# A spectral and binary convolution layer on one core: DVE's high part as an addition with a zero in PSUM, and ACT's spectrum copy behind the norms

## Chip, cores and metric

One core of a Trainium2 chip. The metric is the time of the kernel on the device in microseconds (us). Engines: PE (TensorE), DVE (VectorE), ACT (ScalarE), POOL (GpSimd), SP (SyncE, which here only issues DMAs).

## What is computed

The input x has 16 images of 32 channels of 256 x 256 in fp32. Layer 0 normalizes x over groups of two channels, takes a discrete Hartley transform, mixes the channels with a weight for each of 64 x 64 frequencies, transforms back, adds a bias and x. Layer 1 normalizes again, takes signs, convolves 3 x 3 with binary weights, applies a batch norm and a relu, and adds.

```python
x = x + _L0_conv_ref(_gn(x), L0_conv_weight, L0_conv_bias)
x = x + _L1_conv_ref(_gn(x), L1_conv_weight, L1_conv_gamma, L1_conv_beta, L1_conv_running_mean, L1_conv_running_var)
```

The change lies in the first part: the group norm of x and its transform.

## The kernel before

Four stages run one after the other, each in a block of its own: `weight_stage` (the weights split into two fp16 parts), `forward_stage` (norm and transform of x, the stage of this change), `mix_stage` (channel mixing) and `inverse_stage` (transform back, layer 1, output). Instructions are issued in the order in which each engine's function writes them; semaphores tie the engines.

The forward stage works in units of 8 channels of one image, 4 units an image, 64 in all. `pipeline` (line 216) calls each engine's `step` once per unit and 7 times more to drain. In a step, `at(n)` is the unit n steps back and `there(n)` says whether there is one. Two images (8 steps) make one pass; the first and the last pass are written out, the six between are a hardware loop (`Fori`, line 239) with a back jump after each pass. For unit u the parts are:

- step u: DVE takes the moments of x (`moments_of`, eight `bn_stats`, line 344), subtracts means (`means_of`), PE averages over the partitions twice (line 514), and DVE forms `total` (line 366).
- step u + 1: POOL computes `rstd` by a power (line 422) and `shift` (line 424). ACT normalizes x in place (`norm`, line 453, four instructions of 128x1024). Then the fp16 high part `g_hi` is made: two of the 8 channels by DVE (`high`, line 374, `HI_DVE = 2`), six by ACT (line 466, two instructions).
- step u + 2: POOL subtracts, g_lo = x - g_hi (`split`, line 433, two halves of 128x2048), and PE transforms along the rows (`over_h`, line 528, two halves of 48 matmuls; each waits for its half of g_lo).
- step u + 3: ACT copies the result out of PSUM (`y_high`, line 472, two halves), DVE subtracts for the low part (`y_low`, line 379). After the last unit of an image DVE negates parts of it (`negate`, line 386, four instructions).
- step u + 6: PE transforms along the columns (`over_w`, line 542).
- step u + 7: ACT copies the spectrum out of PSUM (`s_high`, line 479), DVE makes its low part (`s_low`, line 392, which waits for s_high), and after an image's last unit ACT issues four stores (line 488).

The order within a step is what the change touches. DVE: moments_of, y_low twice, means_of, negate, s_low, high, scale_of (`total`). POOL: scale_of, split. PE: average, over_h half 0, average, over_h half 1, over_w. ACT as printed below, in `step` of the scalar block. POOL's scale_of waits for DVE's `total`; split waits for `hi_dve` and `hi_act`, the two makers of g_hi. PSUM holds y_ps, s_ps, st_ps (the averages) and dev_ps, which DVE alone writes and reads.

Of the kernel before, what the change touches and what calls it, by code (L numbers as in the profile page):

```python
# [32 lines left out]
ALU = mybir.AluOpType  # L33
# [216 lines left out]
def forward_stage(nc, x, spec, consts, mean_x, xin, load_weights):  # L250
# [8 lines left out]
    with ExitStack() as ctx:  # L259
        sb = lambda n, s, d=F32: ctx.enter_context(nc.sbuf_tensor(n, s, d))  # L260
        ps = lambda n, s: ctx.enter_context(nc.psum_tensor(n, s, F32))
        sem = lambda n: ctx.enter_context(nc.semaphore(n))
# [3 lines left out]
        g_hi = sb("g_hi", [128, 2, UC, 512], F16)  # L266
# [4 lines left out]
        NG = UC // 2  # L271
# [8 lines left out]
        y_ps = [ps(f"y_ps{i}", [128, 4, 256]) for i in range(2)]  # L280
        s_ps = [ps(f"s_ps{i}", [128, 5, V]) for i in range(2)]
        st_ps = ps("st_ps", [128, 2, NG])
        dev_ps = ps("dev_ps", [128, 2, NG])
        consts_in = sem("consts_in")
        x_in = [[sem(f"x_in{k}{h}") for h in range(2)] for k in range(UNITS)]
        chain = sem("chain")
        moments, averaged, devs = sem("moments"), sem("averaged"), sem("devs")
        rooted, scaled, set_up = sem("rooted"), sem("scaled"), sem("set_up")
        normed_by, g_done, hi_act, hi_dve, lo_pool = (sem(n) for n in ("normed_by", "g_done", "hi_act", "hi_dve", "lo_pool"))
        dft_h, y_hi, y_lo, negated = sem("dft_h"), sem("y_hi"), sem("y_lo"), sem("negated")  # L290
        dft_w, s_hi, s_lo, stored = sem("dft_w"), sem("s_hi"), sem("s_lo"), [sem(f"stored{i}") for i in range(2)]
        HI_DVE = 2
# [3 lines left out]
        NORM, SPLIT, OVER_H, OVER_W = 1, 2, 2, 6  # L296
# [8 lines left out]
        def y_of(i, l, k, half_unit):  # L305
            c0 = k * UC + 4 * half_unit
            return y1[:, i, l, :, :, 1:3, :, c0:c0 + 4].rearrange("p h i s t c -> p (h i) (s t) c")

        def units_before(j, i, k):
            return (2 * j + i) * UNITS + k  # L310

        with nc.Block() as block:
# [23 lines left out]
            @block.vector  # L336
            def _(dve):
                def moments_of(j, i, k):

                    n = units_before(j, i, k)  # L340
                    for c in range(UC):
                        if c % 4 == 0:
                            dve.wait_ge(x_in[k][c // 4], 16 * (2 * j + i + 1))
                        ins = nc.vector.bn_stats(st[:, c, :], xin[:, k, c, :])  # L344
                    ins.then_inc(chain, 1)
                    dve.wait_ge(chain, n * CHAIN + 1)
                    nc.vector.memset(tick[:, :], 0.0)
                    for g in range(NG):
                        ins = nc.vector.bn_aggr(mv[:, g, :], st[:, 2 * g:2 * g + 2, :])  # L349
                    ins.then_inc(moments, 1)  # L350

                def means_of(j, i, k):
                    n = units_before(j, i, k)
                    dve.wait_ge(averaged, 2 * n + 1)
                    nc.vector.tensor_tensor(dev[:, :], mv[:, :, 0], st_ps[:, 0, :], ALU.subtract)
                    nc.vector.tensor_tensor(dev_ps[:, 0, :], mv[:, :, 0], st_ps[:, 0, :], ALU.subtract).then_inc(chain, 1)
                    nc.vector.tensor_scalar(minus_mean[:, k, :], st_ps[:, 0, :], -1.0, None, ALU.mult)
                    nc.vector.tensor_copy(mean_x[:, 2 * j + i, k * NG:(k + 1) * NG], st_ps[:, 0, :])
                    dve.wait_ge(chain, n * CHAIN + 2)
                    nc.vector.tensor_tensor(dev_ps[:, 1, :], dev_ps[:, 0, :], dev[:, :], ALU.mult).then_inc(chain, 1)  # L360
                    dve.wait_ge(chain, n * CHAIN + 3)
                    nc.vector.tensor_tensor(dev[:, :], dev_ps[:, 1, :], mv[:, :, 1], ALU.add).then_inc(devs, 1)

                def scale_of(j, i, k):
                    dve.wait_ge(averaged, 2 * units_before(j, i, k) + 2)
                    nc.vector.tensor_scalar(total[:, k, :], st_ps[:, 1, :], EPS_GN, None, ALU.add).then_inc(normed_by, 1)

                def high(j, i, k, wait):

                    n = units_before(j, i, k)  # L370
                    dve.wait_ge(g_done, 2 * n + 1)
                    if wait:
                        dve.wait_ge(dft_h, 2 * n - 3)
                    nc.vector.tensor_copy(g_hi[:, k % 2, 0:HI_DVE, :], xin[:, k, 0:HI_DVE, :]).then_inc(hi_dve, 1)  # L374

                def y_low(j, i, k, half_unit):
                    dve.wait_ge(y_hi, 2 * units_before(j, i, k) + half_unit + 1)
                    hi, lo = (y_of(i, l, k, half_unit) for l in range(2))
                    nc.vector.tensor_tensor(lo, y_in(half_unit), hi, ALU.subtract).then_inc(y_lo, 1)

                def negate(j, i, l):

                    dve.wait_ge(y_lo, 2 * UNITS * (2 * j + i + 1))
                    for h in range(2):
                        neg, pos = (y1[:, i, l, h, :, s, :, :].rearrange("p i t c -> p i (t c)") for s in (0, 2))
                        ins = nc.vector.tensor_scalar(neg, pos, -1.0, None, ALU.mult)
                    ins.then_inc(negated, 1)

                def s_low(j, i, k):
                    p0, p1 = CH[k]  # L390
                    dve.wait_ge(s_hi, units_before(j, i, k) + 1)
                    nc.vector.scalar_tensor_tensor(out=so[:, i, 1, p0:p1, :], in0=s_ps[k % 2][:, 0:p1 - p0, :], scalar=S_SCALE,
                                                   in1=so[:, i, 0, p0:p1, :], op0=ALU.mult, op1=ALU.subtract).then_inc(s_lo, 1)

                def step(at, there):
                    if there(0):
                        moments_of(*at(0))
                    if there(OVER_H + 1):
                        y_low(*at(OVER_H + 1), 0)
                        y_low(*at(OVER_H + 1), 1)  # L400
                    if there(0):
                        means_of(*at(0))
                    if there(OVER_H + 1) and at(OVER_H + 1)[2] == UNITS - 1:
                        for l in range(2):
                            negate(*at(OVER_H + 1)[:2], l)
                    if there(OVER_W + 1):
                        s_low(*at(OVER_W + 1))
                    if there(NORM):
                        high(*at(NORM), wait=there(NORM + 2))
                    if there(0):  # L410
                        scale_of(*at(0))

                dve.sem_inc(s_lo, 2)
                run(dve, step)

            @block.gpsimd
# [30 lines left out]
            def _(act):  # L447
                def norm(j, i, k):

                    act.wait_ge(scaled, units_before(j, i, k) + 1)  # L450
                    for g in range(NG):
                        c = slice(2 * g, 2 * g + 2)
                        ins = nc.scalar.activation(xin[:, k, c, :], xin[:, k, c, :], ACT.Identity,  # L453
                                                   bias=shift[:, k, g:g + 1], scale=rstd[:, k, g:g + 1])
                        if g % 2:
                            ins.then_inc(g_done, 1)

                def high(j, i, k, wait):

                    n = units_before(j, i, k)  # L460
                    for h in range(2):
                        c = slice(4 * h + HI_DVE * (1 - h), 4 * h + 4)
                        act.wait_ge(g_done, 2 * n + h + 1)
                        if wait:
                            act.wait_ge(dft_h, 2 * n - 3 + h)
                        nc.scalar.copy(g_hi[:, k % 2, c, :], xin[:, k, c, :]).then_inc(hi_act, 1)  # L466
# [7 lines left out]
                def s_high(j, i, k):  # L474
                    p0, p1 = CH[k]
                    act.wait_ge(dft_w, units_before(j, i, k) + 1)
                    if k == 0:
                        act.wait_ge(stored[i], 64 * (j + 1))
                    nc.scalar.mul(so[:, i, 0, p0:p1, :], s_ps[k % 2][:, 0:p1 - p0, :], S_SCALE).then_inc(s_hi, 1)
# [11 lines left out]
                def step(at, there):  # L491
                    if there(OVER_H + 1):
                        y_high(*at(OVER_H + 1), 0, wait=there(OVER_H + 1 + 2 * UNITS))
                    if there(OVER_W + 1):
                        s_high(*at(OVER_W + 1))
                    if there(OVER_H + 1):
                        y_high(*at(OVER_H + 1), 1, wait=False)
                    if there(NORM):
                        norm(*at(NORM))
                        high(*at(NORM), wait=there(NORM + 2))  # L500
                    if there(OVER_W + 1) and at(OVER_W + 1)[2] == UNITS - 1:
                        store(*at(OVER_W + 1)[:2])
# [753 lines left out]
```

## Time and profile before

| | us |
|---|---|
| median of 3 runs | 2135.49 |
| lowest, highest | 2127.04, 2141.31 |
| profiled execution | 2131.22 |
| its span in the trace | 2129.3 |

Over the span PE is busy 69%, DVE 81%, ACT 61%, POOL 35%. The forward stage ends near 835 us. "Idle before, releaser" is the time in which the engine stood still ahead of an instruction, and the instruction whose semaphore ended that. A row of a timeline may merge several instructions of one kind (x2, x4); its second number is then their time together. The granted clock is TensorE's, as a share of full speed.

### The profile page before, as it was taken

The page shows a single profiled execution, that of the slowest core. Times are in us where ns is not written, and L with a number is a line of the kernel's source. Part 1 is how long each engine was busy: PE and PEld are TensorE (multiplying, and loading weights), DVE is VectorE, ACT ScalarE, POOL GpSimd, SP SyncE. Part 2 cuts the span into 40 slices and gives each one's busy share as a digit, 9 for nine tenths or more (in the row PEclk, how much of TensorE's full clock was granted, in tenths as well). Part 3 has the DMA queues.
Part 4 walks back from the last instruction along what each step waited for, and adds up shares of the span by engine and source line. Part 5 has one row for each costly group of instructions (what it writes and reads, how often), then busy time and mean ns, then how long its engine had stood idle before and what let it go on. Part 6 is the DMA issues. An engine that isn't in the chain of part 4 may idle for free. (4 is left out here: it accounts for less than half of the span.)

```text
span 2129.3 us, 63342 instructions
## 1 busy us (share of the span) xinstructions
PE 1469.3 (69%) x25430; PEld 1064.6 (50%) x25430; DVE 1715.1 (81%) x2817; ACT 1298.3 (61%) x1187; POOL 746.1 (35%) x308
## 2 busy tenths in 40 slices
PE   0046766766667664444878888788888878788886
PEld 0046665656656664434875444444444444444442
DVE  7699988989889992111438999899898989989996
ACT  1577868778787882111226667576666666666765
POOL 0078877888788883000002220121120121121000
PEclk9987767777777877555888999999999999999998
DMA  7976656556565657787239999999999999999999
GB/s 316 362 253 206 218 193 210 190 190 220 190 216 189 220 165 236 219 292 253 72 137 214 316 321 312 308 319 314 297 320 304 322 305 308 320 294 326 325 334 281
DMA packets 193971, 552.99 MB, mean 260 GB/s; under 512 B 34720, under 2 KB 69664, under 8 KB 157856
## 3 DMA queue, kind: packets, MB, share of 16 engines
q1 hardware_dynamic: 164000, 405.61, 61.1%
q10 hardware_dynamic: 29696, 143.31, 19.2%
q8 instruction: 223, 3.65, 0.7%
q14 instruction: 52, 0.43, 0.1%
HBM read 346.56 MB, written 168.96 MB: 242 GB/s over the span
## 5 line engine op out<-in xcount | busy, mean ns | idle before, releaser
L433 POOL TENSOR_TENSOR g_lo<-x_or_w,g_hi 128x2048 f16<-128x2048 f32 x128 | 519.6, 4081 | 0.7 <-DVE g_hi L374 0.6
L1161 PE MATMUL c_ps<-whole,taps 128*32 128x512 bf16 x3120 | 416.4, 397 | 99.0 <-DMA split<-whole 93.7
L1161 PE MATMUL c_ps<-split,taps 128*32 128x512 bf16 (+2 forms) x3168 | 417.4, 390 | 0.0
L1023 DVE SCALAR_TENSOR_TENSOR y<-w_ps,out_scale,y 128x512 f32<-128x512 f32 x512 | 359.1, 738 | 60.3 <-PE w_ps L1133 54.2
L977 POOL TENSOR_TENSOR zin<-z_raw,nothing 128x1024 f16<-128x1024 f16 (+1 forms) x45 | 150.9, 3381 | 708.8 <-DMA z_raw<-zfreq 708.8
L1075 ACT ACTIVATE whole<-y,cut_now 128x2048 bf16<-128x2048 f32 x128 | 256.7, 2005 | 232.4 <-DVE y L1023 165.9
L1081 ACT ACTIVATE act_out<-c_ps,bn_shift,inv 128x1024 f32<-128x1024 f32 x256 | 305.7, 1195 | 92.8 <-PE c_ps L1161 64.0
L1030 DVE SCALAR_TENSOR_TENSOR y<-act_out,cols,y 128x1024 f32<-128x1024 f32 x256 | 342.7, 1339 | 22.8 <-ACT act_out L1081 14.1
L528 PE MATMUL y_ps<-bh,g_hi 128*128 128x68 f16 x4096 | 292.0, 222 | 95.9 <-POOL g_lo L433 65.5
L528 PEld LDWEIGHTS y_ps<-bh,g_hi 128*128 128x128 f16 x4096 | 274.8, 116 | 106.3 <-POOL g_lo L433 70.8
L1133 PE MATMUL w_ps<-iw,zrow 128*128 128x256 f16 (+1 forms) x2048 | 295.6, 286 | 38.8 <-issue 25.5
L344 DVE BATCH_NORM_STATS2 st<-x_or_w 128x6 f32<-128x512 f32 x512 | 309.2, 672 | 10.1 <-DMA x_or_w<-x 10.1
L453 ACT ACTIVATE x_or_w<-x_or_w,shift,rstd 128x1024 f32<-128x1024 f32 x256 | 297.0, 1239 | 20.9 <-POOL shift L424 20.9
L528 PE MATMUL y_ps<-bh,g_lo 128*128 128x68 f16 x2048 | 286.8, 222 | 0.0
L1161 PEld LDWEIGHTS c_ps<-whole,taps 128*32 128x32 bf16 x3120 | 140.6, 98 | 280.1 <-issue 135.2
L1133 PEld LDWEIGHTS w_ps<-iw,zrow 128*128 128x128 f16 (+1 forms) x2048 | 183.2, 101 | 167.1 <-issue 82.6
L528 PEld LDWEIGHTS y_ps<-bh,g_lo 128*128 128x128 f16 x2048 | 237.6, 118 | 0.0
L466 ACT CAST g_hi<-x_or_w 128x1024 f16<-128x1024 f32 (+1 forms) x128 | 181.5, 1469 | 0.0
L514 PE MATMUL st_ps<-mv,avg 128*128 128x4 f32 x128 | 29.5, 301 | 210.6 <-DVE mv L349 194.3
L1119 PE MATMUL h_ps<-ih,zin 128*64 128x256 f16 x1952 | 131.4, 278 | 43.9 <-DVE zrow L1004 29.1
L1161 PEld LDWEIGHTS c_ps<-split,taps 128*32 128x32 bf16 (+1 forms) x3168 | 151.3, 98 | 20.6 <-issue 13.5
L666 PE MATMUL t_ps<-s,x_or_w 128*32 128x32 f16 (+1 forms) x4288 | 80.9, 248 | 107.6 <-issue 88.8
(79 smaller groups left out, 1899.9 us busy)
## 6 DMA issues: line engine op xcount, KB each, us to landing
x_or_w<-x SPq DMA_DIRECT2D x128, 1024.0 KB, 5.3
y<-x SPq DMA_DIRECT2D x512, 256.0 KB, 6.6
out<-y ACTq DMA_DIRECT2D x512, 256.0 KB, 6.6
x_or_w<-w_pairs SPq DMA_DIRECT2D x64, 512.0 KB, 7.1
split<-whole SPq DMA_DIRECT2D x96, 258.0 KB, 8.4
s<-spec SPq DMA_DIRECT2D x64, 260.0 KB, 4.5
wt<-w SPq DMA_DIRECT2D x8, 2048.0 KB, 22.6
w_pairs<-w_piece SPq DMA_DIRECT2D x16, 1024.0 KB, 3.9
```

The source lines that it names most:

```text
L344: ins = nc.vector.bn_stats(st[:, c, :], xin[:, k, c, :])
L433: nc.gpsimd.tensor_tensor(g_lo[:, k % 2, half_of(h), :], xin[:, k, half_of(h), :], g_hi[:, k % 2, half_of(h), :], ALU.subtract).then_inc(l ...
L453: ins = nc.scalar.activation(xin[:, k, c, :], xin[:, k, c, :], ACT.Identity, bias=shift[:, k, g:g + 1], scale=rstd[:, k, g:g + 1])
L466: nc.scalar.copy(g_hi[:, k % 2, c, :], xin[:, k, c, :]).then_inc(hi_act, 1)
L528: ins = nc.tensor.matmul(y_ps[half_unit][:, c, FN * h:FN * h + FN], g[:, k % 2, ch, w0:w0 + 128], bh[:, q, l, :], start=at == 0, stop=at = ...
L977: nc.gpsimd.tensor_tensor(zin[:, i, part, :, to:to + 32].rearrange("p s c m -> p (s c) m"), z_raw[:, i, part, :, of:of + 32].rearrange("p ...
L1023: nc.vector.scalar_tensor_tensor(out=s, in0=w_ps[q % 2][:, :, :], scalar=out_scale[:, :], in1=s, op0=ALU.mult, op1=ALU.add).then_inc(y_don ...
L1030: nc.vector.scalar_tensor_tensor(out=s, in0=act_out[:, q, :, :], scalar=layer.cols[:, 0:1], in1=s, op0=ALU.add, op1=ALU.add).then_inc(o_do ...
L1075: nc.scalar.activation(whole[:, at:at + CB, 1:1 + W], y[:, k, :, :], ACT.Sign, bias=cut_now[:, i:i + 1]).then_inc(signed, 1)
L1081: nc.scalar.activation(act_out[:, q, :, :], c_ps[q][:, :, :], ACT.Relu, bias=layer.shift[:, :], scale=layer.inv[:, :]).then_inc(relu_done, 1)
L1133: ins = nc.tensor.matmul(w_ps[q % 2][:, c, :], zrow[0:rows_of[l], i, l, h0:h0 + 4, :].rearrange("v h c -> v (h c)"), iw[0:rows_of[l], l, : ...
L1161: ins = nc.tensor.matmul(c_ps[q][32 * r:32 * r + 32, to:to + m, :], layer.taps[lanes, r, kx, :], tile[lanes, b:b + m, kx:kx + W], start=kx ...
```

## The change

DVE's `high` no longer copies x into fp16 but adds a zero to it. The zero lies in PSUM, in a third column group of dev_ps, set once by a memset at the stage's start; it is read for all elements by a broadcast. In ACT's step `s_high` moves from between the two `y_high` to behind the four norms, ahead of ACT's own `high`.

```diff
-        dev_ps = ps("dev_ps", [128, 2, NG])
+        dev_ps = ps("dev_ps", [128, 3, NG])
...
-        chain = sem("chain")
+        chain, zero_set = sem("chain"), sem("zero_set")
...
-                    nc.vector.tensor_copy(g_hi[:, k % 2, 0:HI_DVE, :], xin[:, k, 0:HI_DVE, :]).then_inc(hi_dve, 1)
+                    nc.vector.tensor_tensor(g_hi[:, k % 2, 0:HI_DVE, :], xin[:, k, 0:HI_DVE, :],
+                                            dev_ps[:, 2, 0:1].unsqueeze(2).to_broadcast((128, HI_DVE, 512)), ALU.add).then_inc(hi_dve, 1)
...
                 dve.sem_inc(s_lo, 2)
+                nc.vector.memset(dev_ps[:, 2, :], 0.0).then_inc(zero_set, 1)
+                dve.wait_ge(zero_set, 1)
                 run(dve, step)
...
                     if there(OVER_H + 1):
                         y_high(*at(OVER_H + 1), 0, wait=there(OVER_H + 1 + 2 * UNITS))
-                    if there(OVER_W + 1):
-                        s_high(*at(OVER_W + 1))
-                    if there(OVER_H + 1):
                         y_high(*at(OVER_H + 1), 1, wait=False)
                     if there(NORM):
                         norm(*at(NORM))
+                    if there(OVER_W + 1):
+                        s_high(*at(OVER_W + 1))
+                    if there(NORM):
                         high(*at(NORM), wait=there(NORM + 2))
```

On ACT, a step of the first pass in which all parts are there, before (line 472 is y_high, 479 s_high, 453 the norms, 466 ACT's high part):

```order
L472 CAST y<-y_ps 128x34x4x4
L479 ACTIVATE so<-s_ps 128x325
L472 CAST y<-y_ps 128x34x4x4
L453 ACTIVATE x_or_w<-x_or_w,shift,rstd 128x1024 x4
L466 CAST g_hi<-x_or_w 128x1024
L466 CAST g_hi<-x_or_w 128x2048
```

The same step on ACT after the change, three lines further down in the file (475 is y_high, 482 s_high, 456 the norms, 469 ACT's high part):

```order
L475 CAST y<-y_ps 128x34x4x4 x2
L456 ACTIVATE x_or_w<-x_or_w,shift,rstd 128x1024 x4
L482 ACTIVATE so<-s_ps 128x325
L469 CAST g_hi<-x_or_w 128x1024
L469 CAST g_hi<-x_or_w 128x2048
```

The spectrum's copy now stands behind the norms, and the two y_high follow each other.

On DVE, the end of the step with negates (line 386) and the beginning of the next, before:

```order
L362 TENSOR_TENSOR dev<-dev_ps,mv 128x4
L386 TENSOR_SCALAR y<-y 128x17x64 x4
L374 CAST g_hi<-x_or_w 128x1024
L366 TENSOR_SCALAR total<-st_ps 128x4
L344 BN_STATS st<-x_or_w 128x6 x8
```

And after (387 is the negates' line now):

```order
L362 TENSOR_TENSOR dev<-dev_ps,mv 128x4
L387 TENSOR_SCALAR y<-y 128x17x64 x4
L374 TENSOR_TENSOR g_hi<-x_or_w,dev_ps 128x1024
L366 TENSOR_SCALAR total<-st_ps 128x4
L344 BN_STATS st<-x_or_w 128x6 x8
```

Nothing moved on DVE: line 374 has another operation in the same place, between the negates and `total`.

## Rows read from the trace of the kernel before

**Rows 1.** Busy time by stretch: length, busy of each engine, PEclk, DMA share, GB/s

```profile
190.00:820.00 630.00, 417.37 (x8635) 400.79 (x8635) 572.76 (x1386) 493.61 (x513) 529.82 (x227) 0.78 0.61 201
```

**Rows 2.** Waits between 110 and 760 us: total us, times, longest

```profile
POOL rstd L422 <- DVE total L366: 117.1, 60, 17.0
ACT so L479 <- PE s_ps L542: 86.2, 42, 4.2
...
PE y_ps L528 <- issue: 21.5, 5, 5.1
```

**Rows 3.** POOL's timeline, 399 to 443 us: start us, length us, what [idle before, releaser]

```profile
414.67 1.01 POOL L422 TENSOR_TENSOR rstd<-total,exponent 128x4 f32<-128x4 f32 x1 [0.70 <-DVE total L366]
...
415.90 8.12 POOL L433 TENSOR_TENSOR g_lo<-x_or_w,g_hi 128x2048 f16<-128x2048 f32 x2
424.71 1.01 POOL L422 TENSOR_TENSOR rstd<-total,exponent 128x4 f32<-128x4 f32 x1 [0.70 <-DVE total L366]
...
425.95 8.12 POOL L433 TENSOR_TENSOR g_lo<-x_or_w,g_hi 128x2048 f16<-128x2048 f32 x2
436.54 1.01 POOL L422 TENSOR_TENSOR rstd<-total,exponent 128x4 f32<-128x4 f32 x1 [2.47 <-DVE total L366]
```

**Rows 4.** DVE's timeline, the same stretch

```profile
414.44 0.15 DVE L366 TENSOR_SCALAR total<-st_ps 128x4 f32<-128x4 f32 x1
...
421.48 0.42 DVE L392 SCALAR_TENSOR_TENSOR so<-s_ps,so 128x260 f16<-128x260 f32 x1
422.01 2.56 DVE L374 CAST g_hi<-x_or_w 128x1024 f16<-128x1024 f32 x1
424.49 0.15 DVE L366 TENSOR_SCALAR total<-st_ps 128x4 f32<-128x4 f32 x1
...
431.56 3.90 DVE L386 TENSOR_SCALAR y<-y 128x1088 f16<-128x1088 f16 x4
435.39 0.41 DVE L392 SCALAR_TENSOR_TENSOR so<-s_ps,so 128x260 f16<-128x260 f32 x1
435.72 0.68 DVE L374 CAST g_hi<-x_or_w 128x1024 f16<-128x1024 f32 x1
436.32 0.15 DVE L366 TENSOR_SCALAR total<-st_ps 128x4 f32<-128x4 f32 x1
```

**Rows 5.** Lines 374 and 386 from 110 to 820 us: duration ns min/median/max, first and last start

```profile
L374 DVE CAST g_hi<-x_or_w x64: 673/2628/3527, 119.7 to 806.2; 128x1024 f16<-128x1024 f32 x64
...
L386 DVE TENSOR_SCALAR y<-y x60: 433/436/2901, 167.8 to 788.2; 128x1088 f16<-128x1088 f16 x60
```

**Rows 6.** DVE's groups by shape from 110 to 820 us: busy us, mean ns | idle before

```profile
L379 DVE TENSOR_TENSOR y<-y_ps,y 128x544 f16<-128x544 f32 x127 | 83.4, 694 | 8.8 <-ACT y L472 8.3
L392 DVE SCALAR_TENSOR_TENSOR so<-s_ps,so 128x260 f16<-128x260 f32 x44 | 18.3, 417 | 0.0
...
L392 DVE SCALAR_TENSOR_TENSOR so<-s_ps,so 128x325 f16<-128x325 f32 x15 | 7.3, 485 | 0.0
```

**Rows 7.** PE's timeline at a back jump of the loop

```profile
279.10 0.27 PE L528 MATMUL y_ps<-bh,g_hi 128*128 128x68 f16 x2 [4.13 <-issue]
```

**Rows 8.** ACT's timeline, 399 to 443 us

```profile
418.73 0.39 ACT L479 ACTIVATE so<-s_ps 128x260 f16<-128x260 f32 x1 [1.09 <-PE s_ps L542]
419.02 0.61 ACT L472 CAST y<-y_ps 128x544 f16<-128x544 f32 x1
419.51 4.64 ACT L453 ACTIVATE x_or_w<-x_or_w,shift,rstd 128x1024 f32<-128x1024 f32 x4
```

**Rows 9.** PE's timeline: second row transform and column transform in two steps

```profile
403.96 0.29 PE L528 MATMUL y_ps<-bh,g_hi 128*128 128x68 f16 x2 [1.09 <-POOL g_lo L433]
...
406.67 2.27 PE L542 MATMUL s_ps<-bv,y 128*128 128x65 f16 x48
...
414.03 0.24 PE L528 MATMUL y_ps<-bh,g_hi 128*128 128x68 f16 x2 [1.76 <-POOL g_lo L433]
...
416.04 2.66 PE L542 MATMUL s_ps<-bv,y 128*128 128x65 f16 x48
```

## The prediction

> **What bounds the kernel now.** I read the busy times by stretch first. The forward stage, the only one touched, runs from about 110 to 835 us. From 190 to 820 us DVE is busy 573 of 630 us, POOL 530, ACT 494, PE 417 at a mean clock of 0.78, and the DMA engines 0.61 of the time [rows 1]. Four engines near their limit and none at it points to a ring of waits between them, so the waits come next. POOL's power operation (line 422) waited for DVE's `total` in 60 steps, 117 us together; ACT's spectrum copy waited 86 us for PE; PE stood at "issue" ahead of the first-transform matmuls 5 times, 21.5 us [rows 2].
>
> The timelines close the ring. POOL's step starts at 414.67 and its two subtractions end at 415.90 + 8.12 = 424.02; the next step starts only at 424.71, after 0.70 idle: 10.05 us in all [rows 3]. Left alone, POOL would need 424.02 - 414.67 = 9.35. On DVE the cast of `g_hi` (line 374) starts at 422.01 and lasts 2.56, so it ends at 424.57, half a microsecond after POOL's subtraction; `total` starts at 424.49 and lets POOL go 0.22 later [rows 4]. The same cast with POOL idle, at 435.72, took 0.68 [rows 4], and over all 64 the durations run from 0.67 to 3.5 with a median of 2.6 [rows 5]. So a cast that comes beside the subtraction of POOL does not run until that has ended, and POOL cannot start its next step until the cast is done. That hand-over of 0.47 + 0.22 = about 0.70 us per step is the price that the change can remove.
>
> Every fourth step is another one. There DVE first negates (line 386, four instructions, shortest 0.43 us, longest 2.9 [rows 5]). They start at 431.56 but are through only at 435.39, 1.32 after the subtraction's end at 425.95 + 8.12 = 434.07. The negates are held up too, and s_low (0.33), the cast (0.60) and `total` follow only then; POOL starts 2.47 after its end [rows 3, 4].
>
> I counted POOL's 63 intervals between its 64 power operations in the timeline: one of 7.3 us at the start, 42 open ones of 10.05, 15 with negates of 11.8, and 5 of about 16, in which PE waits for its code at the loop's back jump.
>
> **DVE's high part.** 64 casts become 64 additions of 128x1024, one operand of them in PSUM. No row has this form. The nearest that is as wide and also reads PSUM and SBUF is line 379, 544 elements in 694 ns; line 392 at 260 and 325 elements took 417 and 485 ns, 1.05 ns an element [rows 6]. Worked out: 694 + 480 x 1.05 = 1.20 us. The next instruction starts 0.08 before the end of the cast's row (0.68 against 435.72 to 436.32 [rows 4]), so it takes 1.11 to 1.12 of the engine, where the free cast takes 0.60: +0.51. The ends for it are 0.68 (no dearer than a free cast) and 2.6 (held up as before). I take 1.11, by lines 379 and 392: these run right beside POOL's subtraction with no stretched duration, and at 260 elements over 44 instructions the mean stays 417.
>
> An open step: DVE needs from `total` (414.44) to the end of s_low 7.04 + 0.33, then 1.11, in all 8.48 [rows 4]. That is less than POOL's 9.35, so the addition hides beside the subtraction and POOL goes on with no gap: -0.70. Without that cover it would cost 0.51. What is late next is POOL itself. Of the 42 open steps, 5 stand right ahead of a back jump. PE's path there, from the subtraction's end over both transforms and the 4.13 us of missing code [rows 7], sets the next `total` whenever POOL's step began, so I count nothing for them. 37 x 0.70 = 25.9 us gained.
>
> A step with negates: they stay as they are, held up until the subtraction's end E. Then 1.32 + 0.33 + 1.11 + 0.22 = 2.98 instead of 2.47: +0.51 in each, 15 x 0.51 = 7.7 us lost. The first such addition, with POOL idle, costs 0.5 more; the last open hand-over in the drain gives 0.6: together nothing.
>
> The Trainium skill ("SBUF — State Buffer", section "SBUF: two separate sides") says that DVE and GpSimd have one port pair in common, held for a whole instruction and taken by a DVE operation that uses both its ports or reads two SBUF tensors, while the loser fully blocks. By that the new addition, with one tensor in PSUM, stays out, which line 379 bears out; but the rule also names the negates, which the change leaves alone, and the trace agrees with its longest 2.9 against 0.43.
>
> **ACT's order.** s_high (0.29 from start to start) moves from between the two y_high behind the four norms, and the norms start that much earlier plus the wait for PE's second transform. Before: s_high 418.73, y_high 419.02, norms from 419.51 [rows 8]. After, in an open step: PE's second half starts 0.06 after E and takes 2.0 to 2.7 us, as the granted clock, whose mean of 0.78 [rows 1] lies between its levels of 1.2 and 2.4 GHz, has it (414.03 to 416.04; 403.96 to 406.67) [rows 9]; y_high with its hand-over takes 0.55; the norms 4.54; s_high 0.39 and 0.05 of hand-over. So s_low may start at E + 0.06 + 2.0 + 0.55 + 4.54 + 0.44 = E + 7.6, at the low clock E + 8.3. E is the start of POOL's next step P when the step is open, so `total` comes at P + 7.6 + 0.33 + 1.11 = 9.04, and with 0.22 POOL's next start is 9.26: just below 9.35. At the low clock it is 9.96, 0.6 over. This is a new wait, DVE's s_low for ACT's s_high, and queued behind it on DVE are the addition and `total`, for which POOL waits. It does not bite in the negate step (E comes later) nor in the one after it, since there ACT starts from POOL's late start; it can in the second and perhaps the third. 10 cycles have such a second step with no back jump in it; with the clock low in some half of them I charge 10 x 0.6 / 3 = 2 us. What the reorder is for shows in the old order: there the norms started 5.5 us after the subtraction's end (419.51 against 413.97, which is 414.67 less the 0.70), the first two end 2.4 later at E + 7.9, and DVE's addition could only then begin, `total` at 9.0. So the two orders come out alike at the high clock; at the low one, where s_high's transform ends later, the new one is the shorter. I count no gain for it. One memset and one wait at the start cost nothing against 725 us.
>
> **Sum.** -25.9 + 7.7 + 2.0 = -16.2 us. The profiled execution took 2131.2 us with a span of 2129.3, so it would go to 2115; the median of the three runs is 4.3 us above it, and from that I forecast 2119. Later stages start earlier by the same amount and are otherwise untouched.
>
> **The rivals.**
> *Larger gain, 0.27.* The code load overlaps the shorter step, the clock stays high, and all 42 open steps gain: 42 x 0.70 = 29.4, less 7.7, plus 0.6: 22 us, 2113. For it: PE has 213 us idle in 630. Against: the back jump's stall begins when PE's last transform ends.
> *ACT's chain binds, 0.14.* The low clock holds (mean 0.78 already) and s_low waits 0.6 in two of three open steps: 37 x 2/3 x 0.6 = 15 instead of 2, so only 3 us gained, 2132.
> *Slower, 0.07.* The addition is held up by POOL as the cast was, because it reads and writes SBUF as well. Then each open step pays 0.51 on top of 10.05 and each negate step too: (42 + 15) x 0.51 = 29, 2164. A held-up open step loses its 0.70 and pays 0.51, 1.21 together, so the balance tips once 16.2 / 1.21 = 13 of the 37 are held up. Against it: lines 379 and 392 beside POOL.
> *The forecast, 0.52.*
>
> **How the numbers follow.** A measurement of this kernel tells about 1% (21 us) from no change. The forecast of 16 us is 0.8%, so nearly all of it, the ACT case, and a little of the larger gain count as same: 0.63. Faster by over 1%: most of the larger gain and a little of the forecast, 0.30. Slower: 0.07. The range 2104 to 2136 holds the forecast with the spread of the runs shown (2127 to 2141), the larger gain with an addition cheaper than 1.11, and the ACT case; it leaves out the slower one.
>
> **What would show it.** In the profile after: line 374 at 1.2 us with its longest near its median; POOL's open steps 9.35 apart with no wait for `total`; negate steps near 12.3, POOL waiting 3.0; a new wait of DVE's s_low for ACT's s_high, in tens of cases but below 0.7 us each; the five long steps no shorter in sum with the one ahead of them. I am wrong if line 374 still ends 0.5 us after POOL's subtraction, if negates start before it, or if open steps stay above 9.6.

## The result: 18 us less, and where they came from

| | before | changed |
|---|---|---|
| median of 5 runs each | 2133.07 | 2114.69 |
| lowest, highest | 2127.04, 2141.31 | 2111.43, 2119.44 |
| ratio, 95% interval | | 0.9915 [0.9896, 0.9934] |
| profiled execution (span) | 2131.22 (2129.3) | 2113.62 (2110.7) |

The forecast was 16 us less; it is 18.4 by the medians and 17.6 by the two profiled executions. The forecast of 2119 was reckoned from the median of three runs, 2135.5; with five it is 2133.1, so 2.4 of the 4.3 us between 2119 and 2114.7 come from the starting value. Of the experiments' executions one of the old order with the negates behind `total` (2361.83) and one of the kernel before beside it (2637.95) ran in a slow state, and the ratios leave them out.

DVE's high part first, line 374 and the negates (now line 387) of the changed kernel, as the view by source line gives them (duration in ns min/median/max):

```profile
L374 DVE TENSOR_TENSOR g_hi<-x_or_w,dev_ps x64: 1198/1210/1222, 119.5 to 791.4; 128x1024 f16<-128x1024 f32 x64
...
L387 DVE TENSOR_SCALAR y<-y x64: 434/436/3599, 164.4 to 805.5; 128x1088 f16<-128x1088 f16 x64
```

All 64 additions take 1.21 us, longest 1.22: none is held up, where the casts ran to 3.5 [rows 5]. The negates are still held up, the longest now for 3.6 us. POOL's timeline of the changed kernel (start us, length us, what, idle before and its releaser):

```profile
396.65 1.01 POOL L425 TENSOR_TENSOR rstd<-total,exponent 128x4 f32<-128x4 f32 x1 [0.24 <-DVE total L366]
...
405.96 1.02 POOL L425 TENSOR_TENSOR rstd<-total,exponent 128x4 f32<-128x4 f32 x1
...
407.21 8.12 POOL L436 TENSOR_TENSOR g_lo<-x_or_w,g_hi 128x2048 f16<-128x2048 f32 x2
416.17 1.01 POOL L425 TENSOR_TENSOR rstd<-total,exponent 128x4 f32<-128x4 f32 x1 [0.83 <-DVE total L366]
...
428.54 1.01 POOL L425 TENSOR_TENSOR rstd<-total,exponent 128x4 f32<-128x4 f32 x1 [3.00 <-DVE total L366]
...
437.88 1.01 POOL L425 TENSOR_TENSOR rstd<-total,exponent 128x4 f32<-128x4 f32 x1
```

Four steps stand here. 396.65 to 405.96 is 9.31 with no wait at its end, and 428.54 to 437.88 is 9.34: POOL now runs without a gap where it waited 0.70 each time [rows 3]. The step to 428.54 has the negates and POOL waits 3.00 before it, where it was 2.47. The step to 416.17 is 10.21: a new wait. DVE's timeline shows what it waited for:

```profile
405.58 0.16 DVE L366 TENSOR_SCALAR total<-st_ps 128x4 f32<-128x4 f32 x1 [0.39 <-PE st_ps L517]
...
414.47 0.43 DVE L393 SCALAR_TENSOR_TENSOR so<-s_ps,so 128x260 f16<-128x260 f32 x1 [1.74 <-ACT so L482]
414.81 1.21 DVE L374 TENSOR_TENSOR g_hi<-x_or_w,dev_ps 128x1024 f16<-128x1024 f32 x1
415.94 0.15 DVE L366 TENSOR_SCALAR total<-st_ps 128x4 f32<-128x4 f32 x1
...
423.02 3.91 DVE L387 TENSOR_SCALAR y<-y 128x1088 f16<-128x1088 f16 x4
426.86 0.41 DVE L393 SCALAR_TENSOR_TENSOR so<-s_ps,so 128x260 f16<-128x260 f32 x1
427.19 1.21 DVE L374 TENSOR_TENSOR g_hi<-x_or_w,dev_ps 128x1024 f16<-128x1024 f32 x1
428.31 0.15 DVE L366 TENSOR_SCALAR total<-st_ps 128x4 f32<-128x4 f32 x1
```

s_low stood 1.74 us for ACT's s_high. ACT's timeline and PE's of the same step say why:

```profile
409.02 0.61 ACT L475 CAST y<-y_ps 128x544 f16<-128x544 f32 x1 [2.18 <-PE y_ps L531]
409.53 4.64 ACT L456 ACTIVATE x_or_w<-x_or_w,shift,rstd 128x1024 f32<-128x1024 f32 x4
414.07 0.37 ACT L482 ACTIVATE so<-s_ps 128x260 f16<-128x260 f32 x1
```

```profile
406.08 0.30 PE L531 MATMUL y_ps<-bh,g_hi 128*128 128x68 f16 x2 [0.53 <-POOL g_lo L436]
408.79 1.39 PE L545 MATMUL s_ps<-bv,y 128*128 128x65 f16 x30
```

PE's second half took 2.71 us (406.08 to 408.79), the longer of the two durations in [rows 9], and the granted clock of this stretch is 0.50, the lower of the two levels; y_high, the norms and s_high follow one on the other, and s_low behind them. Over the stretch, DVE's new wait is 22 us, and POOL's waits fall from 60 to 32 (view of waits, 110 to 745 us, against 110 to 760 in [rows 2]: total, times, longest):

```profile
POOL rstd L425 <- DVE total L366: 102.1, 32, 16.8
...
DVE total L366 <- PE st_ps L517: 32.5, 19, 5.1
DVE so L393 <- ACT so L482: 21.9, 27, 2.3
```

The sum by kind of step, from the starts of POOL's 64 power operations in both traces, in the classes of the prediction (an open step has neither negates nor a back jump; the five open steps right ahead of a jump are counted with it):

| intervals | before | changed | difference | forecast |
|---|---|---|---|---|
| first | 7.3 | 7.7 | +0.4 | 0 with the drain |
| 37 open | 372.2 | 352.3 | -19.9 | -25.9 + 2.0 |
| 15 with negates | 177.2 | 185.2 | +8.0 | +7.7 |
| 5 back jumps with the step ahead | 129.7 | 124.8 | -4.9 | 0 |
| 63 in all | 686.3 | 669.9 | -16.4 | -16.2 |

The drain, from the last power operation to the end of the last s_low, went from 835.6 - 799.8 = 35.8 to 813.6 - 783.1 = 30.4: 5.4 us more. So the forward stage ends 22.0 us earlier, but the last matmul of the mixing only 17.9 (1023.2 to 1005.3).

How far one trace can be trusted shows in a kernel that was traced twice (negates behind `total`, s_high between the norms, below). The forward stage ended at 783.4 and 780.9 us, the drain took 33.4 and 31.7, and from the stage's end to the last matmul of the mixing it was 190.8 and 186.2. Differences of 2 us in the drain and of 4 to 5 us in the mixing can thus arise without any change.

### The profile page after: what moved, and what is told of

It reads as the page before. It is cut to its first block and busy times, and to the rows that moved or that the text cites. A ratio compares the mean times of both kernels' runs of the same rounds, so it can differ in the third digit from the quotient of the medians.

```text
span 2110.7 us, 63344 instructions
## 1 busy us (share of the span) xinstructions
PE 1454.2 (69%) x25430; PEld 1052.1 (50%) x25430; DVE 1671.1 (79%) x2818; ACT 1298.1 (62%) x1187; POOL 742.9 (35%) x308
## 5 line engine op out<-in xcount | busy, mean ns | idle before, releaser
L475 ACT CAST y<-y_ps 128x544 f16<-128x544 f32 x128 | 76.3, 612 | 133.3 <-PE y_ps L531 86.4
```

## The experiments

Medians are of the runs beside runs of the kernel before on the same chip; the ratio is to those.

**The addition alone.** ACT's `step` as before, line 374 as changed.

```diff
+                    if there(OVER_W + 1):
+                        s_high(*at(OVER_W + 1))
                     if there(OVER_H + 1):
                         y_high(*at(OVER_H + 1), 1, wait=False)
                     if there(NORM):
                         norm(*at(NORM))
-                    if there(OVER_W + 1):
-                        s_high(*at(OVER_W + 1))
```

> The addition with the zero in PSUM alone, ACT's order as before. My theory (the cast waits for the end of POOL's subtraction, the addition does not): line 374 near 1.21 us in all 64 rows, open steps of POOL mostly 9.35 instead of 10.05, negate steps 12.3 to 12.4; some open steps over 9.35, where the norms stand behind s_high and the addition waits for the first two of them. Faster than before by 8 to 15 us (ratio 0.993 to 0.996). Rival (the order of ACT is what gains): ratio 0.999 or more.

Measured: 2114.9 us, ratio 0.9918 [0.9898, 0.9937]. That is 16 us, just over the 8 to 15 expected, and by time it can't be told from the whole change (0.9915). Source line 374, and the step that gives the new order its sense, on DVE:

```profile
L374 DVE TENSOR_TENSOR g_hi<-x_or_w,dev_ps x64: 1198/1211/1223, 119.9 to 795.2; 128x1024 f16<-128x1024 f32 x64
```

```profile
406.61 1.22 DVE L374 TENSOR_TENSOR g_hi<-x_or_w,dev_ps 128x1024 f16<-128x1024 f32 x1 [0.74 <-ACT x_or_w L456]
```

In the old order it is the addition itself that waits, for the first two norms, and the step is about 10.3 us. In most cases the next one is 9.9, because `total` waits 0.7 to 0.9 us for PE's averages. Of the 37 open steps 14 are above 9.5 us (12 in the changed kernel), and the sum of the 37 is 355.5 against 352.3.

**The order alone.** The cast as before, ACT's order as changed (`tensor_copy` again in line 374, and nothing else changed back).

> ACT's new order alone, the cast as before. My theory: the cast still ends 0.5 us after POOL's subtraction, open steps stay at 10.05 and negate steps at 11.83; what is gained is only in the drain, where y_high no longer stands behind s_high's wait for PE: 0 to 6 us (ratio 0.997 to 1.0). Rival (the order carries the gain): open steps below 9.8, ratio 0.994 or less.

Measured: 2126.7 us, ratio 0.9979 [0.9963, 0.9995], 4 us less. Line 374 again runs up to 3.5 us:

```profile
L374 DVE CAST g_hi<-x_or_w x64: 672/1824/3523, 119.7 to 807.8; 128x1024 f16<-128x1024 f32 x64
```

The 37 open steps sum to 372.3 as before; the drain takes 831.7 - 800.9 = 30.8 instead of 35.8. So the order's gain is 5 us in the drain, as its theory had it, and nothing in the open steps while the cast is in the way.

**The zero in SBUF.** The same addition, its second operand in SBUF.

```diff
+        zero_sb = sb("zero_sb", [128, 4])
...
-                                            dev_ps[:, 2, 0:1].unsqueeze(2).to_broadcast((128, HI_DVE, 512)), ALU.add).then_inc(hi_dve, 1)
+                                            zero_sb[:, 0:1].unsqueeze(2).to_broadcast((128, HI_DVE, 512)), ALU.add).then_inc(hi_dve, 1)
```

> The changed kernel, with the zero in SBUF instead of PSUM. By the rule that a DVE operation with two SBUF inputs also waits for POOL's subtraction: line 374 is stretched to 2.5 to 3.5 us, open steps 10.05 + 0.51 = 10.56, negate steps 12.37, and the time is 42 x 0.51 + 15 x 0.51 = 29 us over before less 5 for the drain, near 2157. Rival (only operations that are fast when alone are held up, an addition of two SBUF operands is not): line 374 stays at 1.2 us and the time at 2115, as with the zero in PSUM.

Measured: 2157.0 us, ratio 1.012 [1.009, 1.015]: slower than before. The addition's line (375 there), and POOL's timeline:

```profile
L375 DVE TENSOR_TENSOR g_hi<-x_or_w,zero_sb x64: 1201/2885/4057, 119.5 to 833.9; 128x1024 f16<-128x1024 f32 x64
```

```profile
418.48 8.12 POOL L437 TENSOR_TENSOR g_lo<-x_or_w,g_hi 128x2048 f16<-128x2048 f32 x2
427.84 1.01 POOL L426 TENSOR_TENSOR rstd<-total,exponent 128x4 f32<-128x4 f32 x1 [1.24 <-DVE total L367]
```

The shortest is 1.20, the median 2.89, and POOL waits 0.70 + 0.54 in each open step, which then takes 10.6 in all. Only the operand's place differs from the changed kernel, so an addition is held up or not by where its second operand lies. The operation matters too: the cast has a single input in SBUF and is held up all the same [rows 5], and no run here tries a cast from PSUM. This is the slower rival of the prediction made real, at 2157 where it was worked out as 2164 without the drain. The Trainium skill's rule ("SBUF — State Buffer", "SBUF: two separate sides") that a DVE operation with two SBUF inputs and a GpSimd operation block each other holds here, 2.89 against 1.21 us.

**The negates behind `total`.** In DVE's `step` of the changed kernel:

```diff
-                    if there(OVER_H + 1) and at(OVER_H + 1)[2] == UNITS - 1:
-                        for l in range(2):
-                            negate(*at(OVER_H + 1)[:2], l)
                     if there(OVER_W + 1):
                         s_low(*at(OVER_W + 1))
                     if there(NORM):
                         high(*at(NORM), wait=there(NORM + 2))
                     if there(0):
                         scale_of(*at(0))
+                    if there(OVER_H + 1) and at(OVER_H + 1)[2] == UNITS - 1:
+                        for l in range(2):
+                            negate(*at(OVER_H + 1)[:2], l)
```

> The changed kernel, with DVE's negates moved behind total. My theory: POOL's negate step loses its 3.0 us wait (12.37 to 9.35); DVE is through with the negates 1.3 us after the subtraction's end, so the next step is about 10.1 instead of 9.35, the others as before: 3.0 - 0.7 = 2.3 less in each of 15 cycles, 34 us, near 2081 (ratio to before 0.975). Rival (the chain from PE's second half over ACT's norms and s_high to s_low binds next): open steps go to 9.9 to 10.2 and only 5 to 15 us are gained, 2100 to 2110.

Measured: 2085.1 us, ratio 0.9781 [0.9758, 0.9803], 30 us below the changed kernel where 34 were expected. DVE's and POOL's timelines there:

```profile
413.88 0.16 DVE L366 TENSOR_SCALAR total<-st_ps 128x4 f32<-128x4 f32 x1 [0.69 <-PE st_ps L517]
413.99 1.55 DVE L387 TENSOR_SCALAR y<-y 128x1088 f16<-128x1088 f16 x4
```

```profile
414.12 1.43 POOL L425 TENSOR_TENSOR rstd<-total,exponent 128x4 f32<-128x4 f32 x1
```

The 3.0 us wait is gone. Here the negates come when POOL is between its subtractions and run at once, and it is POOL's power operation that is stretched, 1.43 instead of 1.01: the holding up goes both ways. In the trace the 15 negate steps sum to 142.6 instead of 185.2, 42.6 us less. The steps behind them and others give part of it back: the 37 open ones sum to 364.3 (+12), the five ahead of a back jump to 51.6 (+5), where the expectation had 11 us for both. With the drain 3 us longer and the jump steps 2, the forward stage ends 21.2 us earlier than in the changed kernel (792.3 against 813.6). The profiled execution as a whole is 28.0 shorter; the other 6.8 us lie behind the forward stage, in the mixing (188.2 against 191.7 us) and after it, and with one trace each they can't be put down to the negates.

**The negates as an addition with fp16 zeros in PSUM.** In the changed kernel, the negates in their old place; the memset at the stage's start now covers the new columns too:

```diff
-        dev_ps = ps("dev_ps", [128, 3, NG])
+        dev_ps = ps("dev_ps", [128, 11, NG])
...
-                        ins = nc.vector.tensor_scalar(neg, pos, -1.0, None, ALU.mult)
+                        zeros = dev_ps[:, 3:11, :].rearrange("p a b -> p (a b)").bitcast(F16)
+                        ins = nc.vector.tensor_tensor(neg, zeros.unsqueeze(1).to_broadcast((128, PAIRS, 2 * C)), pos, ALU.subtract)
```

> The changed kernel, with each negate written as zero minus y, the zero in PSUM read as fp16, in the old place between means and s_low. My theory: the negates are late only because POOL's subtraction holds them up, so in this form they start at once. If fp16 operands with one in PSUM run at two elements a cycle, one takes 0.69 us and four about 2.5: the negate step is 6.8 + 2.5 + 0.33 + 1.11 + 0.22 = 11.0 instead of 12.37, 1.4 less in 15 steps, 21 us, near 2094. If they run at one element a cycle, 1.25 us each, four 4.7: 13.1 and 11 us slower than the changed kernel, near 2126, with no row stretched either way. Rival (y's layout or its readers make the negates late, not POOL): a first negate of over 2.5 us as before and the step at 12.4.

Measured: 2088.3 us, ratio 0.9808 [0.9762, 0.9853]. The source line and the timeline of DVE:

```profile
L388 DVE TENSOR_TENSOR y<-dev_ps,y x64: 711/714/725, 165.1 to 786.0; 128x1088 f16<-128x1088 f16 x64
```

```profile
413.04 2.62 DVE L388 TENSOR_TENSOR y<-dev_ps,y 128x1088 f16<-128x1088 f16 x4
415.57 0.42 DVE L394 SCALAR_TENSOR_TENSOR so<-s_ps,so 128x260 f16<-128x260 f32 x1
```

An operation that takes 0.71 us against a free one of 0.43 wins, because its longest is 0.73 and not 3.6. So the negates were late by POOL: y's layout and its readers are the same here, and no row is stretched. The mean negate step is 162.5 / 15 = 10.8, where 11.0 was expected. The forward stage ends 19.5 us before that of the changed kernel (794.1), near the 21 expected; by the medians it is 26.

**s_high between the norms.** In the changed kernel:

```diff
-                        norm(*at(NORM))
+                        norm(*at(NORM), (0, 1))
                     if there(OVER_W + 1):
                         s_high(*at(OVER_W + 1))
                     if there(NORM):
+                        norm(*at(NORM), (2, 3))
                         high(*at(NORM), wait=there(NORM + 2))
```

> The changed kernel, with s_high between the second and the third norm. My theory (s_low's wait for s_high is part of what open steps take over 9.35): DVE's waits for s_high, 22 us before, fall under 3; POOL's waits in open steps, about 10 us in all, fall by half or more; 3 to 8 us less than the changed kernel, near 2110. Rival (these steps are late by PE's second half and its averages, s_high only looks late): the waits move from s_low to total or to the addition and the time stays at 2114 within 2.

Measured: 2105.0 us, ratio 0.9876 [0.9839, 0.9912]. The interval overlaps that of the changed kernel (0.9896 to 0.9934), so the gain by time alone is likely and not certain. The trace is plain: no wait of s_low for s_high is left among DVE's, and POOL waits 21 times instead of 32.

```profile
POOL rstd L425 <- DVE total L366: 95.8, 21, 16.3
...
DVE total L366 <- PE st_ps L519: 42.5, 27, 5.9
```

Not one of the 37 open steps is above 9.5 us; they sum to 345.3 instead of 352.3. So those 7 us were the price of s_high behind all four norms, against a place between them; the forward stage ends 7.2 us earlier (806.4). What is left of `total`'s waits for PE costs POOL nothing in open steps.

**Two combinations.** The negates behind `total`, once with s_high between the norms, once with ACT's order of the kernel before.

> Both: negates behind total, s_high between the norms. My theory: 5 to 10 us less than with the negates behind total alone (2085), near 2077; open steps of 10.2 become fewer. Rival (PE's clock and its averages bind): 2085 within 2.

> Negates behind total and the addition, but ACT's order of the kernel before. With the addition alone the order was worth nothing (2115 with either). My theory: now that POOL no longer waits in negate steps, ACT's chain from PE's second half is what remains, and there the old order is the longer one, since its norms stand behind s_high's transform: 5 to 15 us slower than 2085, 2090 to 2100. Rival (the order is worth nothing here too): 2085 within 3.

Measured: 2078.1, ratio 0.9752 [0.9706, 0.9797], and 2084.8, ratio 0.9776 [0.9723, 0.983]. The first is as expected. The second expectation, 2090 to 2100, missed: the old order costs nothing that can be seen here (2084.8 against 2085.1), though the interval is 11 us wide to either side. The trace doesn't settle it either. Its forward stage ends 4 us earlier than with the new order (788.2 against 792.3), but two of its five jump steps took 12.9 and 13.2 us where the others took 16, and its drain is 3 us longer. In the old order DVE's addition waits for the norms (8.9 us in 15 waits) and POOL for ACT's g_hi (4.8 us in 10), in the new one s_low waits for s_high.

**The negates split.** s_high between the norms; the two negates of the high part ahead of s_low in the form with fp16 zeros, the two of the low part behind `total` as they were.

```diff
+                    if there(OVER_H + 1) and at(OVER_H + 1)[2] == UNITS - 1:
+                        negate(*at(OVER_H + 1)[:2], 0)
                     if there(OVER_W + 1):
                         s_low(*at(OVER_W + 1))
...
                     if there(0):
                         scale_of(*at(0))
+                    if there(OVER_H + 1) and at(OVER_H + 1)[2] == UNITS - 1:
+                        negate(*at(OVER_H + 1)[:2], 1)
```

> s_high between the norms, and the negates split: the two of the high part stay ahead of s_low but in the fp16 form with the zero in PSUM (0.71 us a row in the run that had all four so), the two of the low part go behind total. My theory: the first two take 1.25 us of DVE that POOL cannot hold up, so the negate step is 9.7; the last two start just behind total, 0.66 us, and with 9.1 the next step hides them. Cycle 9.7 + 3 x 9.33 = 37.7 instead of 38.1 to 38.8 with all four behind total: 5 to 15 us less than that, near 2070. Rival (the last two still meet POOL's subtraction, and the negate step pays 1.25 besides): no better than 2078, up to 5 us slower.

> The kernel with all four negates behind total and s_high between the norms once more, to stand beside the split version on the same chip: 2078 within 4 (ratio to before 0.975), by either theory.

Measured: 2062.8 us, ratio 0.9667 [0.9652, 0.9682], beside 2075.7, ratio 0.9726 [0.9704, 0.9748] for all four behind `total`. It beats the kernel before by 71 us and the changed one by 52, and the version beside it by 13, within the 5 to 15 expected. DVE's and POOL's timelines of the split version:

```profile
403.46 1.36 DVE L389 TENSOR_TENSOR y<-dev_ps,y 128x1088 f16<-128x1088 f16 x2
404.73 0.42 DVE L397 SCALAR_TENSOR_TENSOR so<-s_ps,so 128x260 f16<-128x260 f32 x1
405.06 1.21 DVE L374 TENSOR_TENSOR g_hi<-x_or_w,dev_ps 128x1024 f16<-128x1024 f32 x1
406.19 0.16 DVE L366 TENSOR_SCALAR total<-st_ps 128x4 f32<-128x4 f32 x1
406.26 1.36 DVE L391 TENSOR_SCALAR y<-y 128x1088 f16<-128x1088 f16 x2
```

```profile
398.82 8.12 POOL L441 TENSOR_TENSOR g_lo<-x_or_w,g_hi 128x2048 f16<-128x2048 f32 x2
406.91 1.19 POOL L430 TENSOR_TENSOR rstd<-total,exponent 128x4 f32<-128x4 f32 x1
...
416.41 1.02 POOL L430 TENSOR_TENSOR rstd<-total,exponent 128x4 f32<-128x4 f32 x1
```

`total` is there at 406.19, before the subtraction ends at 406.94, and POOL goes on without idling: the 15 negate steps take 9.3 each (140.0 in all), better than the 9.7 expected. The step behind them is 416.41 - 406.91 = 9.50, since the last two negates, which meet the subtraction's last 0.7 us (1.36 instead of some 0.8), stretch POOL's power operation to 1.19. But `total` stands ahead of them.

## Why the prediction was right, point by point

- **The ring of POOL's subtraction, DVE's cast and `total`**: shown. Removing the cast's share alone gives 0.9918; with the operand in SBUF the ring closes again, longer by 0.54, about what the addition takes over the free cast.
- **The addition at 1.11 of the engine, and +0.51 in each negate step**: 1.21 a row against 1.20, POOL's wait 3.00 against 2.98 worked out, 15 steps +8.0 against +7.7.
- **-0.70 in an open step**: 9.30 to 9.40 against 10.05, in 25 of the 37.
- **"I charge 10 x 0.6 / 3 = 2 us" for s_low behind s_high**: too small. The run with s_high between the norms puts it at 7.0 us. The wait, the queue behind it and the dependence on PE's second half were as described; how often it bites was not. In all 12 steps above 9.5 DVE's s_low waits for ACT's s_high, and they are 0.57 longer than the rest on average, up to 0.9: the size was right, but 12 steps have it where 10 / 3 were charged. Six of the 12 are the second step after the negates and three the third, as foreseen; three are the one right behind them, which the prediction had excluded. The low clock was the condition in most: nine open steps begin with a granted clock of 0.50 or 0.51 over their first 2.3 us, and eight of them are long (the ninth comes before the first column transform); the other four long ones begin at 0.58 to 1.00. The single waits of s_low, at most 0.7 us by the prediction, average 0.8 and go up to 2.3, because DVE has 9.35 - 8.48 = 0.87 us to spare in an open step before POOL feels it.
- **Nothing for the five back-jump pairs**: wrong by 4.9 us the other way. The prediction let the path over PE set the next `total` "whenever POOL's step began", so that a shorter step ahead of the jump gains nothing. POOL's timelines at the jump of [rows 7], before and after:

```profile
266.52 1.01 POOL L422 TENSOR_TENSOR rstd<-total,exponent 128x4 f32<-128x4 f32 x1 [0.70 <-DVE total L366]
...
282.46 1.01 POOL L422 TENSOR_TENSOR rstd<-total,exponent 128x4 f32<-128x4 f32 x1 [6.57 <-DVE total L366]
```

```profile
261.95 1.01 POOL L425 TENSOR_TENSOR rstd<-total,exponent 128x4 f32<-128x4 f32 x1
...
277.51 1.01 POOL L425 TENSOR_TENSOR rstd<-total,exponent 128x4 f32<-128x4 f32 x1 [6.17 <-DVE total L366]
```

  The step ahead gains its full 0.70 in all five pairs (50.2 to 46.7 us together), and the jump steps don't take it back: they sum to 79.4 before and 78.1 after, and to 79.4 and 79.2 in the runs with the addition alone and with s_high between the norms. So these five gain the 0.70 like the other open steps, as the rival with the larger gain had it; that is 3.5 us of the 4.9, and the other 1.3 are within what jump steps differ by from one execution to the next (single ones run from 15.3 to 16.2). Why PE's path moves with POOL's step isn't shown.
- **The drain at 0.6 with the first step**: 5.4. With the cast in place, ACT's order alone gives 5.0, which I had counted as worth nothing: in the old order y_high stands behind s_high's wait for PE, and in the drain nothing else is there to cover that. The addition alone gives 2.4 (33.4 us), the order another 3.0 on top of it; parts of this size are near the 1.7 between two executions of one kernel.
- The three misses, +5, -5 and -5, with 1 us more gained in the open steps, leave 22 us at the forward stage's end in the traces, and 4 of them are gone after the mixing. In that stage PE's idle time put down to "issue" is 93.9 instead of 88.8 us, before and after:

```profile
L666 PE MATMUL t_ps<-s,x_or_w 128*32 128x32 f16 (+1 forms) x4288 | 80.9, 248 | 107.6 <-issue 88.8 <-DVE s L634 16.7 <-DMA x_or_w<-w_pairs 2.1
```

```profile
L669 PE MATMUL t_ps<-s,x_or_w 128*32 128x32 f16 (+1 forms) x4288 | 80.9, 248 | 111.7 <-issue 93.9 <-DVE s L637 17.8
```

  It doesn't follow from the earlier start. Over the twelve traces this idle time lies between 85.9 and 93.9 us and the mixing between 186.2 and 191.7, and the split version, whose forward stage ends earliest of all (769.3), has 87.8 and 187.1. The changed kernel's trace is the highest of the twelve. That the forecast's 16.2 met 18 is thus partly luck: misses that offset each other, and later stages that differ by some us between executions. Its main terms, -25.9 and +7.7, hold to within 1 us if measured without s_high's wait (345.3 against 372.2 is -26.9).

- **What the order is worth on top of the addition** isn't settled: the traces put the forward stage's end 8.4 us earlier with it (821.9 against 813.6), the medians are 0.2 apart with intervals of 4 us each way. Of the 8.4, the drain has 3.0, the open steps 3.3 and the jump steps 1.3.

## What to carry to other kernels

Where DVE and POOL work side by side, look at the spread of a DVE line (shortest against median), not at its mean: a line at 0.67 and 2.6 us is waiting for POOL inside its own row, and no view of waits names it. An operation that is slower alone but takes one operand from PSUM can be the faster one there. And behind an instruction that may be held up, put nothing that another engine waits for: moving `total` ahead of the negates gained 30 us by the medians where the change itself gave 18, and 21 against 22 in the forward stage of the traces.

## What the runs showed of the hardware

- An addition of 1024 fp32 elements with both inputs in SBUF: 1.20 us alone, median 2.89 beside POOL's subtraction; with one input in PSUM 1.21 in all 64 cases.
- A subtraction of 1088 fp16 elements with one fp16 input in PSUM takes 0.71 us, 0.66 ns an element; the fp32 addition takes 1.18 ns an element. Before the run I had put the subtraction at 0.69 only as one of two cases, the other being 1.25.
- POOL is held up as well: its power operation of 128x4 took 1.43 instead of 1.01 us where DVE's negates came first, and up to 1.46 in that run; in the kernels before and after the change the longest of 64 is 1.04.
- A DVE cast of 1024 fp32 elements takes 0.67 us free and had a median of 2.6 beside POOL's subtraction in the kernel before, though it has one input only.
